# Edge counts and the first projection, block by block: a graph transformer on one core

## The edit

The graph stage no longer stands in front of the first layer. In a block loop of eleven rounds each engine does the counts of block b together with the projection, two blocks behind, in one unrolled order:

- TensorE: counts of block b, transposes of tile b-1, first chunk of the projection of tile b-2, first part of the turning of block b, the bounds of the next block, second chunk of tile b-2, the rest of the turning.
- VectorE: one-hots of block b, statistics of tile b, scores of tile b-3 (with the loads of the next bounds between them), normalization of tile b, the mask of block b.
- ScalarE follows the same order.

The ring of four edge tiles stays. The counts use one set of three banks (4 to 6) in place of two, the turning uses banks 7, 0 and 1, and the closing products of a block are one column wide. The mask no longer waits for the turning. The first two tiles of `x` are loaded before the weights, the others as the transposes free their buffers. The graph's tiles move up in memory, clear of the projection's.

```diff
-        G0 = S_AT
+        G0 = S_AT + 2 * C + 2 * CK * P + C
...
+        def load_first_tiles(e, L, tiles):
+
+            for t in tiles:
+                if t >= 2:
+                    e.wait_ge(L.tp_ready, L.since["tp_ready"] + len(L.groups) * (t - 1))
+                e.dma_start(L.xin[t % 2], by_tile(L.src)[:, t, :]).then_inc(L.x_in[t % 2], 16)
+
         def gat_sync(e, L):
             if not L.spill:
                 load_vectors(e, L)
-            if not L.spill and L.inner is None:
+            if L is layers[0]:
+                load_first_tiles(e, L, range(2, T))
+            elif not L.spill and L.inner is None:
...
             graph_sync(e)
+            load_first_tiles(e, layers[0], range(2))
             for part in range(2):
                 load_projection(e, layers[0], part)
-            e.wait_ge(gs["at_sb"], 3 * T)
-            e.wait_ge(gs["bias"], T)
...
-            for b in range(T):
-                lo = e.value_load(tab[0:1, b:b + 1], min_val=0, max_val=GROUPS - 1)
-                hi = e.value_load(tab[0:1, T + b:T + b + 1], min_val=1, max_val=GROUPS)
-                before = e.value_load(tab[0:1, 2 * T + b:2 * T + b + 1], min_val=0, max_val=T * GROUPS)
-                acc = [banks[3 * (b % 2) + c][0:P, 0:w] for c, (_, w) in enumerate(cuts)]
-                if b >= 2:
-                    e.wait_ge(gs["blk_sb"], b - 1)
-                for c, (_, w) in enumerate(cuts):
-                    e.matmul(acc[c], zero[:, 0:P], zero[:, P:P + w], start=True, stop=False)
-                with e.Fori(lo, hi) as j:
-                    for u in range(PER):
-                        e.wait_ge(gs["oh"], PER * (before + j) + u + 1)
-                        for c, (at, w) in enumerate(cuts):
-                            ins = e.matmul(acc[c], oh_d[u], oh_s[u][:, at:at + w], start=False, stop=False)
-                        ins.then_inc(gs["used"], 1)
-                for c, (_, w) in enumerate(cuts):
-                    ins = e.matmul(acc[c], zero[:, 0:P], zero[:, P:P + w], start=False, stop=True)
-                ins.then_inc(gs["blk_ready"], 1)
-                if b >= 1:
-                    graph_turn(e, b - 1)
-            graph_turn(e, T - 1)
-
-        def graph_turn(e, b):
-
-            e.wait_ge(gs["blk_sb"], b + 1)
-            for g in range(3):
-                if 3 * b + g >= 2:
-                    e.wait_ge(gs["at_sb"], 3 * b + g - 1)
-                bank = banks[6 + (3 * b + g) % 2]
-                for s in range(4 * g, min(T, 4 * g + 4)):
-                    ins = e.transpose(bank[0:P, (s % 4) * P:(s % 4 + 1) * P], a_blk[b % 2][:, s * P:(s + 1) * P],
-                                      ident[0:P, 0:P])
-                ins.then_inc(gs["at_ready"], 1)
+
+        def graph_span(e, b):
+
+            return [load() for load in graph_bounds(e, b)]
+
+        def graph_bounds(e, b):
+
+            return (lambda: e.value_load(tab[0:1, b:b + 1], min_val=0, max_val=GROUPS - 1),
+                    lambda: e.value_load(tab[0:1, T + b:T + b + 1], min_val=1, max_val=GROUPS),
+                    lambda: e.value_load(tab[0:1, 2 * T + b:2 * T + b + 1], min_val=0, max_val=T * GROUPS))
+
+        def graph_block(e, b, lo, hi, before):
+
+            acc = [banks[4 + c][0:P, 0:w] for c, (_, w) in enumerate(cuts)]
+            if b >= 1:
+                e.wait_ge(gs["blk_sb"], b)
+            for c, (_, w) in enumerate(cuts):
+                e.matmul(acc[c], zero[:, 0:P], zero[:, P:P + w], start=True, stop=False)
+            with e.Fori(lo, hi) as j:
+                for u in range(PER):
+                    e.wait_ge(gs["oh"], PER * (before + j) + u + 1)
+                    for c, (at, w) in enumerate(cuts):
+                        ins = e.matmul(acc[c], oh_d[u], oh_s[u][:, at:at + w], start=False, stop=False)
+                    ins.then_inc(gs["used"], 1)
+            for c, (_, w) in enumerate(cuts):
+                ins = e.matmul(acc[c][:, 0:1], zero[:, 0:P], zero[:, P:P + 1], start=False, stop=True)
+            ins.then_inc(gs["blk_ready"], 1)
+
+        def graph_turn(e, b, g):
+
+            if g == 0:
+                e.wait_ge(gs["blk_sb"], b + 1)
+                e.wait_ge(gs["at_sb"], 3 * b)
+            for s in range(4 * g, min(T, 4 * g + 4)):
+                ins = e.transpose(banks[TURN_BANKS[g]][0:P, (s % 4) * P:(s % 4 + 1) * P], a_blk[b % 2][:, s * P:(s + 1) * P],
+                                  ident[0:P, 0:P])
+            ins.then_inc(gs["at_ready"], 1)
 
...
+            def project_with_graph():
+
+                graph_begin(e)
+                told = graph_span(e, 0)
+                for b in range(T + 1):
+                    if b < T:
+                        graph_block(e, b, *told)
+                    if b >= 1:
+                        e.wait_ge(gs["at_sb"], 3 * b)
+                        transposes(b - 1, (b - 1) % 2)
+                    if b == 2:
+                        for c in range(2):
+                            e.wait_ge(L.w_in[c], L.since["w_in"][c] + L.totals["w_in"][c])
+                    if b >= 2:
+                        project(b - 2, b % 2, [0])
+                    if b < T:
+                        graph_turn(e, b, 0)
+                    if b + 1 < T:
+                        told = graph_span(e, b + 1)
+                    if b >= 2:
+                        project(b - 2, b % 2, [1])
+                    if b < T:
+                        if b >= 1:
+                            e.wait_ge(L.xt_ready, L.since["xt_ready"] + 2 + G * b)
+                        graph_turn(e, b, 1)
+                        graph_turn(e, b, 2)
+                    if b == T - 1:
+                        spread_el(range(0, 4))
+                spread_el(range(4, 8))
+                project(T - 1, 1)
+                spread_el(range(8, T))
 
...
+        def keep_block(e, b):
+
+            e.wait_ge(gs["blk_ready"], b + 1)
+            if b >= 2:
+                e.wait_ge(gs["bias"], b - 1)
+            for c, (at, w) in enumerate(cuts):
+                ins = e.activation(a_blk[b % 2][:, at:at + w], banks[4 + c][0:P, 0:w], ACT.Copy)
+            ins.then_inc(gs["blk_sb"], 1)
+
+        def keep_turned(e, b, g):
+
+            e.wait_ge(gs["at_ready"], 3 * b + g + 1)
+            n = min(4, T - 4 * g)
+            e.activation(AT[:, 4 * g:4 * g + n, b * P:(b + 1) * P],
+                         banks[TURN_BANKS[g]][0:P, 0:n * P].rearrange("p (s d) -> p s d", s=n),
+                         ACT.Copy).then_inc(gs["at_sb"], 1)
 
...
+            def keep_with_graph():
+
+                graph_begin_scalar(e)
+                for b in range(T + 1):
+                    if b < T:
+                        keep_block(e, b)
+                        mid(b, b % 2)
+                    if b >= 1:
+                        turned(b - 1, (b - 1) % 2)
+                    if b >= 2:
+                        keep(b - 2, b % 2, None, [0])
+                    if b < T:
+                        keep_turned(e, b, 0)
+                    if b >= 2:
+                        keep(b - 2, b % 2, None, [1])
+                    if b < T:
+                        keep_turned(e, b, 1)
+                        keep_turned(e, b, 2)
+                keep(T - 1, 1, None)
+
...
+        def one_hots(e, b, lo, hi, before):
+
+            with e.Fori(lo, hi) as j:
+                for u in range(PER):
+                    e.wait_ge(gs["used"], PER * (before + j) + u + 1)
+                    apart(e)
+                    e.tensor_scalar(oh_d[u], iota[:, b * P:(b + 1) * P], e_t[:, 0, u, bass.ds(j, 1)], None, ALU.is_equal)
+                    e.tensor_scalar(oh_s[u], iota, e_t[:, 1, u, bass.ds(j, 1)], None, ALU.is_equal).then_inc(gs["oh"], 1)
 
         def graph_bias(e, b):
             e.wait_ge(gs["blk_sb"], b + 1)
-            e.wait_ge(gs["at_ready"], 3 * (b + 1))
             e.tensor_scalar(MB[:, b, :], a_blk[b % 2], 0.0, NONE, ALU.is_equal, ALU.mult).then_inc(gs["bias"], 1)
 
...
-            def score(t, u):
+            def score(t, u, behind=None):
...
+                    if behind is not None:
+                        behind(r)
...
+            def prepare_with_graph():
+
+                told = [load() for load in graph_bounds(e, 0)]
+                for b in range(T):
+                    u, x = b % 2, L.xin[b % 2]
+                    one_hots(e, b, *told)
+                    e.wait_ge(L.x_in[u], L.since["x_in"][u] + 16 * (b // 2 + 1))
+                    norm_a(e, st, x, u, L.half_prep)
+                    told, loads = [], graph_bounds(e, b + 1) if b + 1 < T else []
+                    if b == 3:
+                        e.wait_ge(L.v_in, L.since["v_in"] + L.vectors)
+                    if b >= 3:
+                        score(b - 3, (b - 3) % 2, lambda r, told=told, loads=loads: told.append(loads[r]()) if loads else None)
+                    norm_b(e, st, x, x, u, L.mid, L.since["mid"] + b + 1, L.prepped)
```

(82 more changed lines are left out.)

## The computation

```python
def _gat_layer(x, W, attn_l, attn_r, bias, src, dst, num_heads, head_dim, use_elu):
    z = (x @ W).reshape(N, num_heads, head_dim)
    el = jnp.sum(z * attn_l, axis=-1)
    er = jnp.sum(z * attn_r, axis=-1)
    e = jax.nn.leaky_relu(el[src] + er[dst], NEG_SLOPE)
    m = jax.ops.segment_max(e, dst, num_segments=N)
    ex = jnp.exp(e - m[dst])
    ...
x = x + _L0_gnn_ref(_layernorm(x, axis=-1), L0_gnn_W0, ..., src, dst)   # 3 layers of _gat_layer: heads 12, 12, 1
x = x + _L0_ffn_ref(_layernorm(x, axis=-1)[None], ...)[0]
x = x + _L1_gnn_ref(_layernorm(x, axis=-1), edge_index, ...)            # 2 layers
x = x + _L1_ffn_ref(_layernorm(x, axis=-1)[None], ...)[0]
```

## Where the time went without the edit

| what | value |
|---|---|
| time, median of 3 runs | 3245.89 us |
| the profiled execution, its time | 3254.39 us |
| the profiled execution, its span | 3252.7 us |
| granted TensorE clock, mean of the span | 0.935 |
| TensorE (PE) busy | 2857.2 us, 88% |
| VectorE (DVE) busy | 1938.4 us, 60% |
| ScalarE (ACT) busy | 1150.6 us, 35% |

### Profiler output for the unedited kernel

How to read it: one execution, slowest core, us unless ns; L and a number is a source line. 1 busy time by engine, 2 the same in 40 slices (tenths; PEclk the granted TensorE clock), 3 DMA queues, 4 the chain that set the end, 5 groups by cost and what they waited for, 6 DMA issues and landing times.

```text
span 3252.7 us, 39491 instructions
## 1 busy us (share of the span) xinstructions
PE 2857.2 (88%) x11843; PEld 1887.0 (58%) x11844; DVE 1938.4 (60%) x3795; ACT 1150.6 (35%) x1901; POOL 134.1 (4%) x187
## 2 busy tenths in 40 slices
PE   6868799998969999996968869979999998896993
PEld 4544466665535666564646634458888555465773
DVE  6756999996689999756541134476653234623112
ACT  1121588887247888721103311122121121201110
POOL 0000000000000000000001120000000000000113
PEclk9889899999979999998969989989999999997997
DMA  2000111111011111100135542122213100114536
GB/s 71 0 29 29 56 48 58 51 47 52 1 55 49 47 54 48 59 1 20 59 111 187 198 126 68 48 75 71 80 64 117 58 39 15 35 56 150 178 123 210
DMA packets 81802, 231.05 MB, mean 71 GB/s; under 512 B 14333, under 2 KB 27079, under 8 KB 79177
## 3 DMA queue, kind: packets, MB, share of 16 engines
q1 hardware_dynamic: 58410, 165.02, 13.9%
q0 software_dynamic: 16144, 47.16, 4.8%
q10 hardware_dynamic: 7125, 17.28, 1.5%
HBM read 177.71 MB, written 54.43 MB: 71 GB/s over the span
## 4 chain that ended last, share of the span: by engine, by line
PE 40%; DVE 6%; DMA 4%; issue 2%; ACT 1%; POOL 1%; SPq 0%; DVEq 0%; ACTq 0%; POOLq 0%
PE psum L1159 15%; PE psum L1031 10%; PE psum L1303 5%; PE psum L1312 4%; PE psum L1126 2%; DVE arena L1751 1%; PE psum L1285 1%; PE psum L1251 1%; POOL arena L916 1%; DMA arena<-y_rows,arena 1%; DMA arena<-xn_rows,arena 1%; DMA y_rows<-arena 1%; PE psum L1290 1%; DVE arena L1874 1%; DMA arena<-raw 0%
## 5 line engine op out<-in xcount | busy, mean ns | idle before, releaser
L1031 PE MATMUL psum<-arena 128*125 128x384 f32 (+1 forms) x1776 | 642.3, 521 | 4.8 <-ACT arena L1394 4.5
L1188 PE MATMUL psum<-arena 125*65 125x313 f32 (+1 forms) x1920 | 573.7, 431 | 16.3 <-DVE arena L1862 11.1
L1159 PE MATMUL psum<-arena 125*125 125x256 f32 (+3 forms) x2040 | 510.9, 411 | 4.8 <-DVE arena L1937 4.2
L1031 PEld LDWEIGHTS psum<-arena 128*125 128x125 f32 x1776 | 333.3, 190 | 286.9 <-issue 115.5
L1159 PEld LDWEIGHTS psum<-arena 125*125 125x125 f32 x2040 | 382.1, 188 | 123.6 <-DVE arena L1937 4.5
L1188 PEld LDWEIGHTS psum<-arena 125*65 125x65 f32 x1920 | 261.6, 138 | 236.9 <-issue 17.4
L1887 DVE SCALAR_TENSOR_TENSOR arena<-arena,edge_counts 125x625 f32<-125x625 f32 x480 | 382.3, 806 | 26.0 <-ACT arena L1482 25.9
L1179 PE MATMUL psum<-arena,spread 126*125 126x313 f32 x1240 | 380.3, 428 | 4.3 <-DMA arena<-r_rows 2.1
L1469 ACT ACTIVATE arena<-arena,el 125x625 f32<-125x625 f32 x464 | 374.3, 807 | 0.0
L1818 DVE CUSTOM_DVE_ANT_0 arena<-arena,no_edge_bias 125x1250 bf16<-125x1250 f32 x250 | 363.8, 1455 | 1.2 <-DMA arena<-el_rows 0.6
L1179 PEld LDWEIGHTS psum<-arena,spread 126*125 126x125 f32 x1240 | 233.3, 189 | 120.0 <-issue 5.1
(11 more groups left out here) (220 smaller groups left out, 2670.3 us busy)
## 6 DMA issues: line engine op xcount, KB each, us to landing
arena<-el_rows SPq DMA_DIRECT2D x49, 610.4 KB
arena<-in_L_ffn_W SPq DMA_DIRECT2D x16, 1152.0 KB, 9.1
y_rows<-arena SPq DMA_DIRECT2D x47, 384.0 KB, 2.6
arena<-r_rows SPq DMA_DIRECT2D x22, 610.4 KB
arena<-in_L_w SPq DMA_DIRECT2D x16, 768.0 KB, 6.4
raw<-arena POOLq DMA_DIRECT2D x38, 250.0 KB, 3.2
arena<-raw SPq DMA_DIRECT2D x8, 1000.0 KB
arena<-in_x SPq DMA_DIRECT2D x20, 375.0 KB
```

Of the source, the lines that this page charges most:

```text
L1031: ins = e.matmul(bank[0:P, 0:w], L.xt[u][:, k, :], L.w_sb[:, k, at:at + w], start=(k == 0), stop=(k == L.KT - 1))
L1159: ins = e.matmul(banks[2 + 2 * (j % 2) + c][0:P, 0:w], Ph[half][:, s, d * P:(d + 1) * P], (L.zh[u] if L.spill else L.z)[:, s, at:at + w], ...
L1188: ins = e.matmul(o, L.z[:, s, h, :], Ph[half][:, s, at:to], start=(s == 0), stop=(s == T - 1))
```

## Timing with the edit

The edit saved 1.7% of the run time.

The changed kernel takes 3191.19 us (median of four runs, 3189.57 to 3194.12), the kernel before 3245.36 us: a ratio of 0.9828 (0.9814 to 0.9841), 54 us less. The forecast was 3207 us, between 3195 and 3223; the measured time lies under that range.

The account below looks back on a forecast made before the run. TensorE was to set the pace: two rounds at 17.4 us, seven at 25 and a last of some 27 make 237 us against 276, 39 less, with heads unchanged. Predicted 3207 us, between 3195 and 3223 us 8 times in 10.

Parts of the forecast that it names:

- TensorE sets the pace, VectorE has room: In a full round of counts and projection, TensorE was put at 25 us and VectorE at about 21, so TensorE bounds.
- The drain between the stages, 16 us: Between graph stage and projection, TensorE idles while the first tile of x is loaded and normalized; the change removes 16 us.
- A round of 25 us: Full TensorE round: about 11.5 us counting with opening products, 7.9 projection, 2.5 transposes and turning, 3 bounds, copies and waits.
- the bounds, copies and waits: Last item of TensorE's full round, put at 3 us of the 25.
- the two rounds ahead of them: First two rounds, without projection, put at 17.4 us each.
- the rest up to the row maxima: Last round, until the scores of tile 7 are taken, put at some 27 us.
- the 276 us before: Time of the kernel before from 29 us until the row maxima begin at 304.6 us; forecast to become 237 us.
- VectorE's head start of four tiles: At a block's edge, VectorE has four edge tiles ready when TensorE returns from projection; no separate size given.
- The side of the forecast that would have been slower: In-order queues serialize VectorE's 21 us and TensorE's 10: rounds 31 us, 285 against 276, 3255 us; slower by over 0.2%: 0.03.

## Review

### Why the prediction was right in kind and too small

**The main cause.** The change gains 54 us because TensorE, which sets the pace of a round, no longer waits between pieces of work: it was idle for 22.3 us of the counting stage, 16.1 us between the stages and 8.8 us of the projection, and with the change it is busy for 168.9 of 168.9 us from 71 us until the last full round ends, at a granted clock of 1.00. In the two traces the stretch up to the row maxima is 61 us shorter (that of the kernel before is of a long execution): 42 us are idle time that is gone, and 19 us are shorter busy time, with a higher clock and narrow closing products. Put back or taken away by themselves, the parts come to about the measured gain: the early loads with the other side parts are worth 14 us, the stalls at the edges of the blocks 25 us, and the timelines give 14 us for the projection (below): 53 of 54 us, each part known to some us only.

**TensorE sets the pace, VectorE has room: right.** The forecast gave VectorE 21 us of work in a round of 25. With the change VectorE is busy for 143.2 of the 168.9 us, some 18 us a round, and waits 17.2 us in seven rounds for TensorE's products. When a wait for ScalarE's copies was put back in TensorE's way, with a gap of 0.74 us, a round grew by 0.95 us.

**The drain between the stages, 16 us: about right.** With the loads of x ahead of time and the other side parts of the change, but no interleaving, the kernel took 3234.0 us, 13.7 us under the kernel before (8 to 18 by the interval); 3.25 of 16.11 us of the wait at the seam stayed.

**A round of 25 us: the step that failed.** The forecast put 11.5 us on counting, 7.9 on projection, 2.5 on transposes and turning, and 3 on the bounds, copies and waits. Measured, a round of 60 products of counting took 21.7 us: 12.2 with opening and closing, 7.7, 1.8, and nothing at all for the last item. Over seven rounds that item is 21 us. The seven rounds took 155.3 us (65.22 to 220.56 us, opening products to opening products, one round with 72 products) where the forecast had 175, the two rounds ahead of them 36.0 us in place of 34.8, and the rest up to the row maxima 23.5 in place of 27. So the window came out 61 us shorter in the traces, not 39. The forecast carried a stall of the kernel before over as if the operation had a price. It has one only on an empty queue: with the bounds loaded right before the counts, where the kernel before had them, the time stayed at 3188.5 us. With a wait for ScalarE's copies put there the kernel took 3196.2 us, and with that wait and the loads behind it 3216.3 us, with a gap of 2.65 us at each edge. Nearly half of the gain, 25 of 54 us, goes with these two together, while neither the place of the loads nor the wait alone explains it.

The other end of the sum had an error of the opposite sign: the 276 us before were read from an execution of 3254 us, 8.5 us above the median from which the gain was then taken. With a window of 215 us after, as measured, the same sum gives 3185 us, 6 us too little. How much of the 8.5 us lies in that window no run shows.

The Trainium skill, Perfetto Trace Analysis, section Sequencer Loop, says that a sequencer pushes engine instructions into a queue where they wait for their semaphores, and carries out control instructions itself. The page does not name loads of registers; if they are of the second kind, the traces agree: they vanish behind queued products, and show as 1.9 us (2.65 - 0.74) where the queue has run out.

**The clock.** The forecast did not price it, but its 11.5 us of counting hold only at the full clock: 60 products took 11.7 us in blocks at 1.00 and up to 13.8 us in blocks of the kernel before at a lower one. Filling the gaps of the kernel before with products of zeros, which saves no work, kept the clock of the counting stage at 1.00 and gave 3240.0 us, 7.7 us less. Behind a gap of 1.45 us the three opening products took 1.30 us in one block of the kernel before, and 0.74 us in another, which then ran its 60 products at the full clock in 11.70 us; so not every gap has that cost.

**VectorE's head start of four tiles: right, and small.** Without it a round grew by 1.0 us and the kernel took 3195.2 us.

**What no run takes apart.** The kernel with both stalls put back is still 29 us faster than the kernel before. The side parts account for about 14 of these. The rest is about what the timelines show for the projection. Before, it took 82.75 us from its first transposes (217.31 us) to those of the tenth tile, with waits for the normalized tiles and a slow start: nine transposes, eight tiles of products, and the spreading of the first scores. The side parts left that as it was (82.87 us). In the rounds the same pieces take 68.9 us: nine times 0.68, eight times 7.74, and 0.90 for the spreading. That is 14 us less. It is read from the two timelines, the first row before, the others after; no run took it away by itself.

```profile
300.06 0.86 PE L1021 MATMUL psum<-ident,arena 125*128 125x125 f32 x6 [1.10 <-DVE arena L1690]
```

```profile
239.79 1.04 PE L1117 MATMUL psum<-ident,elr 125*125 125x125 f32 x8
240.69 0.86 PE L1034 MATMUL psum<-ident,arena 125*128 125x125 f32 x6
```

The side of the forecast that would have been slower, VectorE's and TensorE's work following each other in a round of 31 us, did not come up: both engines were busy at the same time, and the round took 21.7 us.

### What to carry to other kernels

A stall that a trace shows beside an operation is not that operation's price: ask what the engine's queue held when it was reached. Work of two stages that share a limiting engine, put in one order so that each wait of one falls under work of the other, can win more than the sum of the stalls that one would list, because the clock comes with it: here 61 us between the traces, with 47 us of idle time before. When sizing such a change, take the round as the sum of the limiting engine's own pieces first, and add waits only where a semaphore is still open when that engine comes to it.

### What the runs showed of the hardware

- Three loads of bounds into TensorE's registers: no gap with products queued (0.0 us at seven edges); 1.45 us of idle time in the kernel before behind two short transposes; 1.24 and 1.23 us in the first two rounds of the changed kernel, behind four transposes, with no projection between; 2.65 us in all behind a wait.
- The start is not the same from execution to execution: the first opening products began at 29.26, 26.64, 28.29, 27.79 and 26.85 us in five traces of kernels whose loads begin alike, after a wait of 13.1 us for the list of edges in the first of them (9.7 us in the kernel before). No run here tells why.
- The clock fell behind idle times of 1.45 us in some blocks and not in others of the same execution: opening products of 1.30 us behind one such gap, of 0.74 us behind another. Nor did the length of the gap decide it: with the wait and the late bounds, gaps of 2.65 to 2.75 us behind rounds in which TensorE had no other idle time left the opening products at 0.74 us at all seven edges from 71 us on, and five of the seven blocks behind them at the higher clock throughout. The Trainium skill, TensorE: Matmul & The Clock Gate, Part 1, gives the two levels, 1.2 and 2.4 GHz, and says that the number of slow products varies between runs of one kernel. The traces agree with two levels, and show the variation within one execution; with one trace of each kernel they cannot show it between runs.
